# A graph-attention kernel's prologue: normalising on ScalarE alone, and a sum of squares split between GpSimd and VectorE

## The diff under test

Four parts of `x` are loaded in place of three, and their limits are 4, 10 and 18 tiles. ScalarE normalises all 26 tiles, two at the start and then two ahead of each turn of the pipeline, in place of 16 tiles by VectorE and 10 by ScalarE. GpSimd adds the two halves of each row of squares (128 numbers to 64), VectorE sums the 64; the squares and the halves have two buffers each. GpSimd's order is: three parts' powers, the halvings of steps 0 and 1, the power of step 0, the fourth part's power, then for each step `g` from 2 on its halving and the power of step `g-1`. VectorE takes the fourth part's statistics behind `project(1, 1)`. The pipeline's loops are unrolled.

```diff
-    PARTS = [0, 4, 14, T]
-    BY_VECTOR = [(0, 10), (14, 20)]
+    PARTS = [0, 4, 10, 18, T]
...
-        sq_sb = scratch[:, 1, :]
+        sq_sb = sb("sq_sb", [P, 2, 2 * CH], F32)
+        half_sb = sb("half_sb", [P, 2, CH], F32)
...
 # GpSimd
-                if i > 0:
-                    pool.wait_ge(rstd_done, i + 1)
-                    nc.gpsimd.tensor_tensor(shift[:, at], neg_mean[:, at], rstd[:, at], ALU.mult).then_inc(shift_done, 1)
+                pool.wait_ge(rstd_done, i + 1)
+                nc.gpsimd.tensor_tensor(shift[:, at], neg_mean[:, at], rstd[:, at], ALU.mult).then_inc(shift_done, 1)
+
+            def halve(g, b):
+                pool.wait_ge(squared, g + 1)
+                if g >= 2:
+                    pool.wait_ge(ss_summed, g - 1)
+                sq = sq_sb[:, b, :].rearrange("p (a n) -> p a n", a=4)
+                nc.gpsimd.tensor_tensor(half_sb[:, b, :].rearrange("p (a n) -> p a n", a=4), sq[:, :, 0:P // 2], sq[:, :, P // 2:P],
+                                        ALU.add).then_inc(halved, 1)
...
-            for i in range(len(PARTS) - 1):
+            for i in range(3):
                 rstd_part(i)
-            spread(pool, norms, G, 2, 2, 1)
+            halve(0, 0)
+            halve(1, 1)
+            norms(0, 0)
+            rstd_part(3)
+            for g in range(2, G):
+                halve(g, g % 2)
+                norms(g - 1, (g - 1) % 2)
+            norms(G - 1, (G - 1) % 2)
...
 # ScalarE
-                    if at_least(i, 2):
-                        act.wait_ge(ss_summed, i - 1)
-                    nc.scalar.activation(sq_sb, proj_bank(k4 - 1)[:, :], ACT.Square).then_inc(squared, 1)
+                    if at_least(i, 3):
+                        act.wait_ge(halved, i - 2)
+                    nc.scalar.activation(sq_sb[:, o, :], proj_bank(k4 - 1)[:, :], ACT.Square).then_inc(squared, 1)
...
-            project(0, 0)
-            project(1, 1)
-            normalise(10, 14)
-            project(2, 2)
-            normalise(20, 23)
-            project(3, 3)
-            normalise(23, T)
-            f_high(0)
-            with act.Fori(1, G // 4) as turn:
-                for k in range(4):
-                    project(turn * 4 + k, k)
-            f_high(1)
-            for i in range(G // 4 * 4, G + 2):
-                project(i, i % 4)
+            normalise(0, 2)
+            for i in range(G + 2):
+                normalise(2 * i + 2, min(2 * i + 4, T))
+                project(i, i % 4)
+                if i >= G - 1:
+                    f_high(i - (G - 1))
...
 # VectorE
-                    dve.wait_ge(squared, i + 1)
+                    dve.wait_ge(halved, i + 1)
...
-                    nc.vector.tensor_reduce(ss[:, b, :], sq_sb.rearrange("p (a n) -> p a n", a=4),
+                    nc.vector.tensor_reduce(ss[:, b, :], half_sb[:, b, :].rearrange("p (a n) -> p a n", a=4),
...
             statistics(0)
             statistics(1)
-            normalise(0, PARTS[1])
             statistics(2)
-            normalise(PARTS[1], 10)
             project(0, 0)
-            normalise(14, 17)
             project(1, 1)
-            normalise(17, 20)
-            project(2, 2)
-            project(3, 3)
-            with dve.Fori(1, G // 4) as turn:
-                for k in range(4):
-                    project(turn * 4 + k, k)
+            statistics(3)
+            for i in range(2, G // 4 * 4):
+                project(i, i % 4)
```

More of the change, by code:

```diff
@@ L207, in graph_attention_moe @@
         id_ready, shift_done = sem("id_ready"), sem("shift_done")
-        f_done, f_done2 = sem("f_done"), sem("f_done2")
+        f_done = sem("f_done")
         f_hi_done, f_lo_done = sem("f_hi_done"), sem("f_lo_done")
         wt_ps, wt_done = sem("wt_ps"), sem("wt_done")
-        ft_ps, ft_copied, proj_ps, squared = sem("ft_ps"), sem("ft_copied"), sem("proj_ps"), sem("squared")
+        ft_ps, ft_copied, proj_ps, squared, halved = sem("ft_ps"), sem("ft_copied"), sem("proj_ps"), sem("squared"), sem("halved")
         ss_summed, ss_clamped, rnorm_done = sem("ss_summed"), sem("ss_clamped"), sem("rnorm_done")
@@ L245, in proj_bank @@
             return bank[(g - G) % 4]
-        def normed(n):
-            by_vector = sum(max(0, min(b, n) - a) for a, b in BY_VECTOR)
-            return by_vector, n - by_vector
         def wait_alone(eng, what, value):
@@ L585, in project @@
                 if i < G:
[L586 to L590, removed]
+                    pe.wait_ge(f_done, 2 * i + 2)
                     if i >= 2:
@@ L821, in f_high @@
                 at = slice(PARTS[i], PARTS[i + 1])
[L822 to L825, removed]
+                act.wait_ge(f_done, PARTS[i + 1])
                 nc.scalar.copy(f_aug[:, at, 0:D], f_sb[:, at.start * D:at.stop * D].rearrange("p (t d) -> p t d", d=D)).then_inc(f_hi_done, 1)
@@ L845, in normalise @@
             def normalise(first, last):
-                act.wait_ge(shift_done, 1 if last <= PARTS[2] else 2)
                 for t in range(first, last):
+                    act.wait_ge(shift_done, next(i for i in range(1, len(PARTS)) if t < PARTS[i]))
                     nc.scalar.activation(f_sb[:, t * D:(t + 1) * D], x_sb[:, t * D:(t + 1) * D], ACT.Identity,
-                                         scale=rstd[:, t:t + 1], bias=shift[:, t:t + 1]).then_inc(f_done2, 1)
-            project(0, 0)
-            project(1, 1)
-            normalise(10, 14)
-            project(2, 2)
-            normalise(20, 23)
-            project(3, 3)
-            normalise(23, T)
-            f_high(0)
-            with act.Fori(1, G // 4) as turn:
-                for k in range(4):
-                    project(turn * 4 + k, k)
-            f_high(1)
-            for i in range(G // 4 * 4, G + 2):
+                                         scale=rstd[:, t:t + 1], bias=shift[:, t:t + 1]).then_inc(f_done, 1)
+            normalise(0, 2)
+            for i in range(G + 2):
+                normalise(2 * i + 2, min(2 * i + 4, T))
                 project(i, i % 4)
+                if i >= G - 1:
+                    f_high(i - (G - 1))
             def probabilities(c, u):
@@ L908, in chunk @@
                     if isinstance(c, int) and c == 0 and u == 1:
-                        f_high(2)
+                        f_high(3)
                     if at_least(c, 2) and u == 2:
@@ L980, in statistics @@
                 nc.vector.tensor_scalar(var_eps[:, at], mean_var[:, at, 1], LN_EPS, None, ALU.add).then_inc(var_done, 1)
[L982 to L986, removed]
             def q_low(g, b):
```

## The computation

```python
f = layernorm(x)                                   # the prologue
Qn, Kn = cos_normalize(f @ Wq.T), cos_normalize(f @ Wk.T)   # the prologue
att = softmax(where(adj > 0, Kn @ Qn.T, NEG), axis=1)
prop = where(any(adj, axis=1), att @ f, f)
x = x + 0.5 * prop + 0.5 * f
x = x + mixture_of_experts(layernorm(x), top=2)    # 16 experts, silu(h1) * h2
```

## The kernel as it stood

| what | value |
|---|---|
| median of 3 runs | 475.19 us (473.0 to 475.39) |
| the profiled execution | 473.16 us, span 471.5 us |
| busy share of the span | PE 87%, DVE 79%, ACT 67%, POOL 58% |
| 26 to 36 us of the span, busy of 10.00 us | PE 8.63, DVE 9.83, ACT 7.23, POOL 5.03 |
| 72 to 100 us of the span, busy of 28.00 us | PE 28.00, DVE 24.08, ACT 21.09, POOL 11.99 |
| granted TensorE clock from 0 to 100 us | 1.00 |

### Its profile

How to read it: one execution, slowest core, us unless ns; L and a number is a source line. 1 busy time by engine, 2 the same in 40 slices (tenths; PEclk the granted TensorE clock), 3 DMA queues, 4 the chain that set the end, 5 groups by cost and what they waited for, 6 DMA issues and landing times.

```text
span 471.5 us, 15088 instructions
## 1 busy us (share of the span) xinstructions
PE 409.2 (87%) x4868; PEld 347.9 (74%) x4869; DVE 371.3 (79%) x1112; ACT 316.5 (67%) x792; POOL 273.4 (58%) x350
## 2 busy tenths in 40 slices
PE   1787899999999999999999999996887978889910
PEld 0555798999999999999999999996464545656600
DVE  5899979797979888997979888885677846667615
ACT  1776767687777868686777768683565657777800
POOL 4545824175757475565757474663567777566620
PEclk9999999999999999999999999998799999999965
DMA  8500488646647565647556572201222333222049
GB/s 236 211 0 3 157 274 318 220 146 214 182 174 228 175 207 199 218 155 245 175 181 200 186 215 110 67 14 34 59 76 73 137 110 96 69 74 82 26 119 315
DMA packets 43957, 70.48 MB, mean 149 GB/s; under 512 B 5066, under 2 KB 27229, under 8 KB 43796
## 3 DMA queue, kind: packets, MB, share of 16 engines
q1 hardware_dynamic: 34740, 54.00, 37.3%
q0 software_dynamic: 5776, 14.38, 8.5%
q10 hardware_dynamic: 3408, 1.70, 1.2%
HBM read 60.29 MB, written 10.82 MB: 151 GB/s over the span
## 4 chain that ended last, share of the span: by engine, by line
PE 46%; DVE 21%; issue 15%; DMA 6%; ACT 6%; POOL 3%; DVEq 1%; SPq 1%; POOLq 0%; ACTq 0%
DVE p_lo L1034 4%; PE bank L634 4%; PE bank L629 4%; PE o_ps L663 4%; PE o_ps L664 4%; PE o_ps L665 4%; PE bank L631 4%; PE bank L630 4%; DVE mask L1027 3%; PE bank L747 3%; PE bank L760 3%; PE bank L749 2%; PE bank L748 2%; DMA qk_hi<-expert_rows 2%; ACT bank L876 2%
## 5 line engine op out<-in xcount | busy, mean ns | idle before, releaser
L875 ACT ACTIVATE p_hi<-bank 128x512 f16<-128x512 f32 x169 | 101.1, 598 | 62.7 <-PE bank L634 61.5
L1034 DVE TENSOR_TENSOR p_lo<-bank,p_hi 128x512 f16<-128x512 f32 x169 | 115.8, 686 | 28.8 <-ACT bank L876 27.8
L663 PE MATMUL o_ps<-f_aug,p_hi 128*128 128x129 f16 x676 | 124.3, 219 | 2.8 <-DVE p_lo L1034 2.8
L664 PE MATMUL o_ps<-f_aug,p_hi 128*128 128x128 f16 x676 | 124.3, 221 | 0.0
L665 PE MATMUL o_ps<-f_aug,p_lo 128*128 128x129 f16 x676 | 123.7, 219 | 0.0
L876 ACT ACTIVATE bank<-bank 128x512 f32<-128x512 f32 x169 | 100.9, 597 | 0.0
L629 PE MATMUL bank<-qk_hi 128*128 (+1 forms) x338 | 92.2, 273 | 2.7 <-DVE mask L1027 2.7
L634 PE MATMUL bank<-id,mask 128*128 128x128 f16 x676 | 93.2, 220 | 0.0
L631 PE MATMUL bank<-qk_hi,qk_lo 128*128 (+1 forms) x338 | 92.4, 273 | 0.0
L630 PE MATMUL bank<-qk_lo,qk_hi 128*128 (+1 forms) x338 | 92.3, 273 | 0.0
L540 POOL DMA_INDIRECT expert_rows<-adj_sb,y_idx x67 | 65.4, 976 | 31.9 <-issue 21.4
(11 more groups left out here) (191 smaller groups left out, 890.2 us busy)
## 6 DMA issues: line engine op xcount, KB each, us to landing
adj_sb<-in_adj_dram SPq DMA_DIRECT2D x24, 768.0 KB, 5.1
adj_sb<-in_adj_dram SPq DMA_DIRECT2D x12, 1024.0 KB
adj_sb<-in_adj_dram SPq DMA_DIRECT2D x12, 767.0 KB, 5.5
w_raw<-in_L_ffn_w_dram POOLq DMA_DIRECT2D x12, 512.0 KB, 5.8
adj_sb<-routed_rows SPq DMA_DIRECT2D x67, 65.0 KB, 1.9
out_dram<-x_sb SPq DMA_DIRECT2D x5, 320.0 KB, 5.4
qk_hi<-expert_rows SPq DMA_DIRECT2D x4, 320.0 KB, 8.0
qk_lo<-expert_rows ACTq DMA_DIRECT2D x4, 320.0 KB, 8.6
```

What stands on the lines that cost most here:

```text
L663: nc.tensor.matmul(o_ps[:, a, 0:D + 1], p_hi[:, b, at], f[:, 0:D + 1], start=first, stop=False)
L664: nc.tensor.matmul(o_ps[:, a, 0:D], p_hi[:, b, at], f[:, LO:LO + D], start=False, stop=False)
L875: nc.scalar.activation(p_hi[:, b, :], bank[b][:, :], ACT.Exp).then_inc(p_hi_done, 1)
L1034: nc.vector.tensor_tensor(p_lo[:, b, :], bank[b][:, :], p_hi[:, b, :], ALU.subtract).then_inc(p_lo_done, 1)
```

## Timing with the edit

Slower: a run takes 1.4% more time than it did.

The kernel became slower: 479.66 us (median of 6 runs, 479.12 to 480.11) against 472.81 us for the kernel before (6 runs, 470.8 to 475.39). The ratio is 1.014, with a 95% interval of 1.0102 to 1.0178, or about 5 to 8 us. The profiled execution took 480.11 us.

A forecast was written before the change was run, and what follows sets the result against it. VectorE looked like the prologue's bound, with a two-step loop across engines just as close. Loop plus 7 us, the start's 3 us mostly lost, the end giving back about 2: plus 5 us, likeliest 480, 8 in 10 between 474.5 and 485.

The forecast's parts named there:

- The loop, step by step: Prologue: two-step loop through ScalarE's normalising and GpSimd's halving and power, 5.6 us, 2.8 a step against 2.0; plus 7 us.
- The start: Prologue's start: about 3 us earlier, most of it lost as GpSimd waits for the last part's statistics and power.
- The end: Prologue's end: two steps without normalising give back about 2 us; the delay passes to the end, plus 5 us.
- The rival: Prologue: engine work paces steps, ScalarE at 2.0 us each; start's 3 us stay, 472 us; faster by over 0.5%: 0.13.

## Looking back

### Why the prediction was right

It forecast 480 us, between 474.5 and 485, with slower as likeliest; 479.66 us was measured. The mechanism held, a loop across engines that the change lengthens. That the time fits to half a microsecond is luck: the forecast was plus 5 us on the 475.19 us that three runs of the kernel before had given, and the runs gave plus 6.9 us on 472.81.

**What the change did.** It took work off the fullest engine and lengthened a loop across engines. Before, VectorE was nearly full in the prologue (9.83 of 10 us), so work taken off it looks like a gain. But the scaling of step j+2 already stood behind a chain that starts at the scaling of step j: its transpose, then the square of step j+3, then its sum. The square waited for TensorE's projection, which stands behind that transpose; ScalarE's copies were done only 0.1 us earlier. That chain was as long as VectorE's work, 4.0 us for two steps. The change put a halving (0.73 us) and, through GpSimd's program order, a power (1.02 us) behind the square where a sum and a clamp had stood: 0.95 us more. It put two tiles' normalising (0.8 us) ahead of the square on ScalarE: 0.43 us more, since the projection had allowed for the rest. The chain grew to 5.37 us, and VectorE's spare time became waiting.

**The main cause is the halving on GpSimd.** With the halving alone undone, and everything else of the change kept, the loop took 4.39 us for two steps in place of 5.37, and the kernel 473.75 us in place of 479.66, no slower than before (473.17, ratio 1.001). Step 2 was also scaled 1.4 us earlier then, since GpSimd had less to do at the start. The halving saved VectorE 0.27 us of its sum (0.69 to 0.42) and cost 0.95 us per turn of the loop (0.87 to 1.82 us from the square to the scaling): with the power put ahead of the halving, 0.45 us of that went away (the kernel took 480.48 us all the same, since its steps began later), and the other 0.5 are the halving with its handover. With the halving gone, the normalising on ScalarE costs nothing by the end of the prologue: slower steps (2.2 us in place of 2.0) and an earlier start offset each other. The Trainium skill, "GPSIMD Engine Reference", section "Engine selection", advises VectorE for elementwise work on a tile and puts GpSimd at about half its speed with two inputs. By that page the move is a poor bargain, and the trace agrees on this case: GpSimd's add of 128x256 takes 0.73 us where VectorE's subtraction of 128x512 takes 0.68, though no run puts the add itself on VectorE, and about half of the loss is the order. The same skill's "Perfetto Trace Analysis", section "Optimizing Scalar/DVE Operations", says that offloading from a saturated VectorE, even to GpSimd, may make sense, and that between these two it might not help because they share a read port. Here it made no sense, since VectorE's fullness was not the only limit; of a shared port the rows show nothing, VectorE's scaling takes 0.69 us in both kernels, also where a halving runs beside it.

**The loop, step by step.** The prediction said 5.6 us for two steps; 5.37 were measured, with 1.82 us from the square to the scaling where it said 1.9. It priced nine steps at 0.8 us each, plus 7 us in all. From the scaling of step 3 to that of step 9 the six steps took 16.10 us against 12.05, 0.67 a step or plus 4.0. The one step from 2 to 3 took 4.59 us against 2.02, plus 2.6: it is a long one (the scalings come in turn about 2.0 and 3.4 us apart), and TensorE's clock was low in it, which the forecast had no term for. So the loop was priced a little high, and the slow step made up for most of that.

**The start.** It said that some 3 us are won and mostly lost behind the fourth part's statistics and power. The first feature transposes came 3.3 us earlier (7.45 against 10.77 us), and 0.5 us of that was left at the scaling of step 2 (23.72 against 24.25). With the fourth part's power moved behind the power of step 3, and nothing else, the kernel took 476.77 us, 2.9 us less: that wait was on the path. The 2.9 us and the 5.9 us of the halving overlap, since what the wait held back was a halving; they can't be added.

**The end.** This term was too large. It said that steps without normalising give back about 2 us; the last three steps took 6.7 us against 7.2, so 0.5. The errors of the terms offset each other: the delay at the last scaling (start -0.5, the step from 2 to 3 +2.6, the next six +4.0, the end -0.5) was 5.6 us where 5 were forecast. Nor did it just pass to the end, as the prediction said: it was 4.5 us at the end of the attention, and the stage behind took 2.4 us longer, for a cause that stays open.

**The rival.** That ScalarE's 2.0 us of work pace the steps, and the time is 472 us, did not hold: no engine was above 7.51 of 10 us busy while steps took 2.7 us, and with the power put ahead of the halving, the same work, a step took 2.47 us. With the halving undone ScalarE was busy 9.27 of 10 us at 2.2 us a step, so there its work lies close to the limit as well.

### What to carry to other kernels

When the fullest engine of a pipelined stage is relieved, first add up the longest loop through all engines, in each one's program order, over as many steps as it spans: here it was as long as the full engine's work, so relieving that engine alone could not speed the steps up, and what was put on the loop lengthened it at once. Work for an idle engine belongs off that loop, and an operation that waits for something else must not stand ahead of it in that engine's order. When a wait is moved, look for the new loop that the move closes: with the normalising put behind the square, TensorE's projection came to stand on a loop of one step, and the kernel took 5.7 us more, nearly all of it in turns with the projection at 1.9 us in place of 1.03.

### What the runs showed of the hardware that I had not expected

The wait at the start also lowered TensorE's clock. In the changed kernel TensorE stood idle from 17.7 to 22.7 us; the projections that followed took 1.80 us in place of 1.03, and the granted clock from 20 to 26 us was 0.72 on average, between the levels of 1.2 and 2.4 GHz. From the transposes to the end of the projection it was 3.13 us (22.74 to 25.87), where a later turn took 1.74 (29.06 to 30.80). The two operations behind that idle time:

```profile
22.74 1.12 PE L616 MATMUL o_ps<-id,scratch 128*128 128x128 f32 x4 [5.01 <-DVE scratch L998]
...
24.07 1.80 PE L606 MATMUL bank<-wqk_t,scratch 128*128 128x256 f32 x4
```

Without that wait the clock stayed at full speed, with TensorE idle for no more than 1.8 us at a time from 16 to 30 us. The two lines are the stretch from 20 to 30 us, first of the changed kernel:

```profile
20.00:30.00 10.00, 5.60 (x28) 4.73 (x29) 5.90 (x14) 4.47 (x11) 6.66 (x10) 0.83 0.00 1
```

then of the kernel with the fourth power later:

```profile
20.00:30.00 10.00, 6.07 (x37) 4.72 (x38) 6.62 (x15) 6.40 (x16) 8.03 (x10) 1.00 0.00 0
```

The wait is there with the halving undone as well: TensorE idle for 4.32 us, then a granted clock of 0.52 from 20 to 26 us. With the normalising behind the square it fell too, 0.50 from 26 to 36 us, behind 3.35 us of idle time. There it weighed most, because the projection stands on the loop: steps of 3.84 us with projections of 1.9 us, then 2.75 us once the clock had risen. Whether the slow steps themselves kept the clock down is not shown.

The granted clock is not the whole of it. In the first 17 us the projections of the kernel before took 1.9 to 2.1 us as well, and the view gives a clock of 1.00 there; the length of the operations is the surer reading.
